# First loads split over two queues, and a result product as two 64-row halves in two banks

**Trace summary.** The page is one execution under the profiler, slowest core; times in us unless marked ns, Lnnn a source line. Parts: engine busy times, 40 slices in busy tenths (PEclk is TensorE's granted clock), DMA queues, the critical chain, the costliest instruction groups (busy, mean ns, idle before and its releaser), DMA issues.

```text
span 1369.4 us, 23882 instructions
## 1 busy us (share of the span) xinstructions
PE 1118.6 (82%) x7504; PEld 873.7 (64%) x7504; DVE 926.5 (68%) x4028; ACT 643.9 (47%) x1605; POOL 454.9 (33%) x411
## 2 busy tenths in 40 slices
PE   2059999999986895899999656798898889989876
PEld 1036777777765563666666435687787778878865
DVE  2025666666664896788888523687779788879972
ACT  0014444444433687456565345454554455446431
POOL 1003343443343674111112422243434343434421
PEclk9989999999998798899999776799999999999987
DMA  3402222221000000000000010000000000000000
GB/s 107 117 19 57 67 75 67 63 76 48 1 1 1 0 1 0 1 1 0 0 0 1 28 44 1 1 5 6 3 6 3 6 4 6 3 6 3 7 7 5
DMA packets 20888, 28.97 MB, mean 21 GB/s; under 512 B 3759, under 2 KB 20208, under 8 KB 20786
## 3 DMA queue, kind: packets, MB, share of 16 engines
q1 hardware_dynamic: 20786, 27.84, 6.9%
HBM read 26.01 MB, written 1.82 MB: 20 GB/s over the span
## 4 chain that ended last, share of the span: by engine, by line
PE 39%; issue 21%; DVE 19%; SPq 8%; POOL 7%; ACT 4%; DMA 1%; POOLq 0%; DVEq 0%; ACTq 0%
PE psum L1555 7%; PE psum L1551 5%; DVE work L1032 3%; PE psum L1782 3%; SPq L377 3%; POOL late L565 2%; DVE work L1139 2%; DVE late L1379 2%; PE psum L1667 2%; PE psum L1591 2%; DVE late L1367 2%; PE psum L1775 2%; DVE late L1299 2%; PE psum L1681 2%; PE psum L1715 2%
## 5 line engine op out<-in xcount | busy, mean ns | idle before, releaser
L1510 PE MATMUL psum<-a_wcat,work 128*121 128x258 f32 (+1 forms) x640 | 168.2, 400 | 30.5 <-DVE work L1139 30.5
L565 POOL TENSOR_TENSOR late<-late,kmask 96x648 f32<-96x648 f32 x88 | 116.1, 1330 | 171.6 <-ACT late L861 171.3
L1032 DVE SCALAR_TENSOR_TENSOR work<-psum,rstd,work 126x256 f32<-126x256 f32 x256 | 108.7, 479 | 89.5 <-PE psum L1555 89.4
L1510 PEld LDWEIGHTS psum<-a_wcat,work 128*121 128x121 f32 (+1 forms) x640 | 110.6, 187 | 70.1 <-issue 35.7
L1555 PE MATMUL psum<-work,late 128*126 128x256 f32 x512 | 128.1, 393 | 0.0
L1555 PEld LDWEIGHTS psum<-work,late 128*126 128x126 f32 x512 | 91.5, 189 | 32.8 <-issue 22.0
L694 ACT ACTIVATE work<-work 126x512 f32<-126x512 f32 x64 | 40.6, 634 | 151.2 <-DVE work L1032 151.2
L1782 PE MATMUL psum<-late 96*108 96x216 f32 x528 | 106.2, 351 | 0.0
L1782 PEld LDWEIGHTS psum<-late 96*108 96x108 f32 x528 | 92.2, 177 | 5.1
L471 POOL TENSOR_TENSOR y_mem<-work 126x512 f32<-126x512 f32 x32 | 40.5, 1267 | 147.3 <-DVE work L1064 147.3
L1379 DVE MATCH_REPLACE8 late<-late 108x36 f32<-108x36 f32 x528 | 87.8, 182 | 0.0
(11 more groups left out here) (219 smaller groups left out, 2739.6 us busy)
## 6 DMA issues: line engine op xcount, KB each, us to landing
late<-in_x SPq DMA_DIRECT2D x32, 346.5 KB
late<-in_x SPq DMA_DIRECT2D x32, 220.5 KB
late<-in_x SPq DMA_DIRECT2D x32, 110.2 KB
out<-late SPq DMA_DIRECT2D x22, 81.0 KB
work<-in_wqkv SPq DMA_DIRECT2D x2, 436.5 KB
y_mem<-in_a_w SPq DMA_DIRECT2D x1, 480.0 KB
y_mem<-in_pw SPq DMA_DIRECT2D x1, 480.0 KB
work<-in_wproj SPq DMA_DIRECT2D x2, 168.0 KB
```

The costliest lines, as they stand in the source:

```text
L565: nc.gpsimd.tensor_tensor(fr.kx[:, half, :].rearrange("p (i h t) -> p i h t", i=GI, h=6), keys.broadcast_to([HALF, GI, 6, T3]), kept.broad ...
L1032: last = nc.vector.scalar_tensor_tensor(out=z1[p % 2][0:NT1, 2 * c + i, 0:NW], in0=psum[0:NT1, 2 * i + h, at:at + NW], scalar=rstd1[b % 2] ...
L1510: last = nc.tensor.matmul(psum[0:st.nt, c, 0:columns], patches(st, xbuf[par], c, kk), st.wcat_all[0:rows, kk, 0:columns], start=(kk == 0), ...
```

**Starting point.**

| what | value |
|---|---|
| median of 3 runs | 1371.72 us (1367.24 to 1372.01) |
| the profiled execution: time, span | 1371.18 us, 1369.4 us |
| busy over the span: PE, DVE, ACT, POOL | 82%, 68%, 47%, 33% |
| mean granted TensorE clock | 0.926 |
| chain of waits, share of the span: PE, issue, DVE, queue of SP | 39%, 21%, 19%, 8% |
| result product L1591, 128 x 260, 128 records | 34.5 us busy, 392 ns each |
| image products L1551 (64 rows), L1555 (128 rows), 512 records each | 74.4 us and 128.1 us busy |
| VectorE's scaling L1032, 126 x 256, x256 | 108.7 us busy, 479 ns each |
| VectorE's division L1064, 126 x 512, x32 | 22.2 us busy, 693 ns each |
| one pair of images: three loads of 346.5, 220.5 and 110.2 KB | 677 KB |

**Reference program.**

```python
def _prm_exp(x, w):
    xd = jnp.sum(x * x, -1, keepdims=True) * 0.5
    return jnp.exp(jnp.einsum('btd,md->btm', x, w) - xd) / jnp.sqrt(jnp.float32(w.shape[0]))

def _performer(x, n1g, n1b, kqvw, kqvb, projw, projb, ..., wrand):     # EMB = 64, M = 32
    h = _ln(x, n1g, n1b)
    k, q, v = split(h @ kqvw + kqvb)
    kp, qp = _prm_exp(k, wrand), _prm_exp(q, wrand)
    D = jnp.einsum('btm,bm->bt', qp, jnp.sum(kp, 1))[..., None]
    kptv = jnp.einsum('btd,btm->bdm', v, kp)
    y = jnp.einsum('btm,bdm->btd', qp, kptv) / (D + 1e-08)
    y = v + (y @ projw + projb)
    ...                                        # layer norm, gelu MLP, residual

t = _unfold(x, 7, 4, 2)                        # 441 tokens of 147 values per image
t = _performer(t, *a1)
t = _unfold(image(t), 3, 2, 1)                 # 121 tokens of 576 values
t = _performer(t, *a2)
...
```

**Change tried.** ScalarE's queue issues the loads of the first four pairs, before its other work; SyncE issues the other pairs after both sets of weights. The second performer's weights are folded just ahead of the first image product, behind the six periods of statistics, and their folded part goes through bank 6 where it went through bank 5, which the statistics use. In the result product the block-diagonal right side now holds two copies of the factor side by side instead of four; the product is made by four matmuls of 64 rows and 130 columns (rows 0 to 63 for chunks 0 and 1 into bank 6, rows 64 to 127 for chunks 2 and 3 into bank 7), where there were two of 128 rows and 260 columns, one bank for each image. VectorE reads the sum columns through a reordered view, and divides in two operations, one for each bank.

```diff
--- before.py
+++ after.py
@@ -220,7 +220,7 @@
         yn1 = one_tile(P, G, EMB)
         kv1 = one_tile(EMB + 1, 2, NCH, M)
         qT1 = one_tile(P, 2, NT1)
-        mp1 = one_tile(P, 2, NCH * (EMB + 1))
+        mp1 = one_tile(P, 2, 2 * (EMB + 1))
         xd1 = sb("xd1", [P, G, 2])
         stat1 = sb("stat1", [P, NCH, 4 * BATCH])
         sqm1 = sb("sqm1", [P, NCH, 2 * BATCH])
@@ -229,8 +229,8 @@
         rstd1 = [sb(f"rstd1_{i}", [P, NCH, 2 * BATCH]) for i in range(2)]
         half1 = sb("half1", [P, NCH * 2 * BATCH])
         real3 = sb("real3", [P, 1])
-        den1 = sb("den1", [P, 2, NCH])
-        rec1 = sb("rec1", [P, 2, NCH])
+        den1 = sb("den1", [P, 2, 2, 2])
+        rec1 = sb("rec1", [P, 2, 2, 2])
         slots = late[:, 0:SLOTS * 3 * XW].rearrange("p (n u t) -> p n u t", n=SLOTS, u=3)
 
         square_tile = carver(xsqbuf)
@@ -366,17 +366,17 @@
                 return 4 * NPAIR
             return {"rstd": 2 * NBATCH, "kqsq": 2 * NPAIR, "xd": 2 * NPAIR, "w_set": 2, "taps": 0}.get(name, NPAIR)
 
-        def load_pair(sp, p):
+        def load_pair(eng, p):
 
             slot, to = slots[:, p % SLOTS, :, :], slot_in[p % 4]
             if p >= 4:
-                sp.wait_ge(to, 48 * (p // 4))
+                eng.wait_ge(to, 48 * (p // 4))
             if p >= SLOTS:
-                sp.wait_ge(k["main"], 4 * (p - SLOTS) + 4)
+                eng.wait_ge(k["main"], 4 * (p - SLOTS) + 4)
             src = a["x"][2 * p:2 * p + 2, :, :].rearrange("n p t -> p n t")
-            sp.dma_start(slot[0:2 * PIX, 0:2, 0:XCOLS], src).then_inc(to, 16)
-            sp.dma_start(slot[2 * PIX:P, 0:2, 0:T1], src[EMB:2 * PIX, :, S1:XCOLS]).then_inc(to, 16)
-            sp.dma_start(slot[:, 2, 0:T1], a["x"][2 * p:2 * p + 2, 0:EMB, S1:XCOLS]).then_inc(to, 16)
+            eng.dma_start(slot[0:2 * PIX, 0:2, 0:XCOLS], src).then_inc(to, 16)
+            eng.dma_start(slot[2 * PIX:P, 0:2, 0:T1], src[EMB:2 * PIX, :, S1:XCOLS]).then_inc(to, 16)
+            eng.dma_start(slot[:, 2, 0:T1], a["x"][2 * p:2 * p + 2, 0:EMB, S1:XCOLS]).then_inc(to, 16)
 
         def store_group(sp, j, par):
             sp.wait_ge(res_ready[par], j + 1)
@@ -398,9 +398,7 @@
                     sp.dma_start(dst[:, :], a[st.name + "_" + src]).then_inc(st.w_in, 16)
                 if st.stage == 1:
                     sp.wait_ge(zeroed, 1)
-                    for p in range(SLOTS):
-                        load_pair(sp, p)
-            for p in range(SLOTS, NPAIR):
+            for p in range(4, NPAIR):
                 load_pair(sp, p)
 
             sp.wait_ge(k["y"], NPAIR)
@@ -718,7 +716,7 @@
             act.wait_ge(k["mp"], p + 1)
             for c in range(NCH):
                 rows = slice(M * c, M * c + M)
-                last = nc.scalar.activation(mp1[rows, :, (EMB + 1) * c:(EMB + 1) * (c + 1)],
+                last = nc.scalar.activation(mp1[rows, :, (EMB + 1) * (c % 2):(EMB + 1) * (c % 2 + 1)],
                                             psum[rows, 4, MP1:MP1 + 2 * (EMB + 1)].rearrange("p (i e) -> p i e", i=2),
                                             ACT.Copy)
             last.then_inc(k["mp_copied"], 1)
@@ -823,6 +821,9 @@
 
         @block.scalar
         def _(act):
+            act.wait_ge(zeroed, 1)
+            for p in range(4):
+                load_pair(act, p)
             act.wait_ge(const_set, 1)
             act_one(act)
             act_mlp(act, one)
@@ -990,7 +991,7 @@
                 rows = st.kp if c < st.nk else P
                 dve.wait_ge(w["folded"], st.t0 + st.nk + 1)
                 dst = st.wcat[:, c, WK:WK + 2 * M] if c < st.nk else st.bias[:, WK:WK + 2 * M]
-                nc.vector.tensor_copy(dst, psum[0:rows, 5, 2 * M * c:2 * M * (c + 1)]).then_inc(w["folded_copied"], 1)
+                nc.vector.tensor_copy(dst, psum[0:rows, 6, 2 * M * c:2 * M * (c + 1)]).then_inc(w["folded_copied"], 1)
             nc.vector.tensor_scalar(st.w1c[:, :], st.w1[:, :], st.cols[:, 0:1], None, ALU.mult).then_inc(w["mlp_scaled"], 1)
             dve.wait_ge(w["mlp_summed"], c0)
             dve.wait_ge(w["mlp_scaled"], c0)
@@ -1053,17 +1054,19 @@
                                            op0=ALU.mult, op1=ALU.add).then_inc(k["arg"], 1)
 
         def dve_back1(dve, p):
-            yp = psum[0:NT1, 6:8, 0:NCH * (EMB + 1)].rearrange("p i (c e) -> p i c e", c=NCH)
+            yp = psum[0:NT1, 6:8, 0:NCH * (EMB + 1)].rearrange("p h (i c e) -> p h i c e", i=2, c=2)
             dve.wait_ge(k["yp"], p + 1)
-            nc.vector.tensor_scalar(den1[0:NT1, :, :], yp[:, :, :, EMB], 1e-8, None, ALU.add).then_inc(k["den"], 1)
+            nc.vector.tensor_scalar(den1[0:NT1, :, :, :], yp[:, :, :, :, EMB].rearrange("p h i c -> p h c i"), 1e-8, None, ALU.add).then_inc(k["den"], 1)
             dve.wait_ge(k["den"], p + 1)
-            nc.vector.reciprocal(rec1[0:NT1, :, :], den1[0:NT1, :, :]).then_inc(k["rec"], 1)
+            nc.vector.reciprocal(rec1[0:NT1, :, :, :], den1[0:NT1, :, :, :]).then_inc(k["rec"], 1)
             dve.wait_ge(k["rec"], p + 1)
             if p:
                 dve.wait_ge(k["y"], p)
-            nc.vector.tensor_tensor(yn1[0:NT1, :, :].rearrange("p (c i) e -> p i c e", i=2), yp[:, :, :, 0:EMB],
-                                    rec1[0:NT1, :, :].unsqueeze(3).broadcast_to([NT1, 2, NCH, EMB]), ALU.mult
-                                    ).then_inc(k["yn"], 1)
+            for h in range(2):
+                last = nc.vector.tensor_tensor(yn1[0:NT1, NCH * h:NCH * h + NCH, :].rearrange("p (c i) e -> p c i e", i=2),
+                                               yp[:, h, :, :, 0:EMB].rearrange("p i c e -> p c i e"),
+                                               rec1[0:NT1, h, :, :].unsqueeze(3).broadcast_to([NT1, 2, 2, EMB]), ALU.mult)
+            last.then_inc(k["yn"], 1)
 
         def dve_var1(dve, b):
             n = 2 * BATCH
@@ -1084,6 +1087,8 @@
 
         def dve_one(dve):
             for p in range(-AHEAD, NPAIR + 2):
+                if p == 0:
+                    dve_prepare(dve, two)
                 if 0 <= p < NPAIR:
                     dve_z1(dve, p, 0, 0)
                     dve_z1(dve, p, 0, 1)
@@ -1253,7 +1258,6 @@
             dve.wait_ge(const_set, 1)
             dve_prepare(dve, one)
             dve_set1(dve)
-            dve_prepare(dve, two)
             dve_one(dve)
             dve.wait_ge(zeroed, 2)
             dve_mlp(dve, one)
@@ -1489,7 +1493,7 @@
                 pe.wait_ge(w["turned_copied"], st.t0 + c + 1)
                 for s in range(2):
                     at = 2 * M * c + M * s
-                    last = nc.tensor.matmul(psum[0:rows, 5, at:at + M], turned[:, c, s * rows:(s + 1) * rows],
+                    last = nc.tensor.matmul(psum[0:rows, 6, at:at + M], turned[:, c, s * rows:(s + 1) * rows],
                                             st.wT[:, :], start=True, stop=True)
                 last.then_inc(w["folded"], 1)
             pe.wait_ge(w["mlp_scaled"], c0)
@@ -1587,14 +1591,21 @@
             pe.wait_ge(k["mp_copied"], p + 1)
             if p:
                 pe.wait_ge(k["yn"], p)
+            w = 2 * (EMB + 1)
             for i in range(2):
-                last = nc.tensor.matmul(psum[0:NT1, 6 + i, 0:NCH * (EMB + 1)], qT1[:, i, :], mp1[:, i, :],
-                                        start=True, stop=True)
+                for h in range(2):
+                    rows = slice(EMB * h, EMB * h + EMB)
+                    last = nc.tensor.matmul(psum[0:NT1, 6 + h, w * i:w * i + w], qT1[rows, i, :], mp1[rows, i, :],
+                                            start=True, stop=True, skip_group_check=True)
             last.then_inc(k["yp"], 1)
 
         def pe_one(pe):
             pe.wait_ge(k["w_set"], 2)
             for p in range(-AHEAD, NPAIR + 2):
+                if p == 0:
+                    pe_prepare(pe, two)
+                    pe.wait_ge(w["folded_copied"], one.nk + two.nk + 2)
+                    pe.wait_ge(w["mlp_set"], 2)
                 if 0 <= p < NPAIR:
                     pe_main1(pe, p, 0)
                 if 0 <= p - 2:
@@ -1697,9 +1708,6 @@
             pe.wait_ge(const_in, 32)
             pe.wait_ge(const_set, 1)
             pe_prepare(pe, one)
-            pe_prepare(pe, two)
-            pe.wait_ge(w["folded_copied"], one.nk + two.nk + 2)
-            pe.wait_ge(w["mlp_set"], 2)
             pe_one(pe)
             pe_mlp(pe, one)
             pe_performer(pe, two)
```

**Outcome.** Change in run time: -5.3%.

The changed kernel takes 1296.12 us (median of 4 runs, 1295.99 to 1304.18) against 1371.36 us: a ratio of 0.9472, 95% interval 0.9431 to 0.9513. It is faster by 75 us, 19 us more than forecast.

What follows compares the result with a forecast made beforehand. The prediction took late loads to bound the start, and the result product, capped by VectorE, to be on the steady part's chain: 1371.7 - 50 - 6 = 1315 us, between 1304 and 1330.

Steps and rivals of the forecast that it cites:

- 50 us at the start: Kernel start, before the first image product: two load queues and later preparation of the second weights save 50 us.
- 6 us in the steady part: Steady part: the result product in halves shortens each pair by about 0.2 us, 6 us over 32.
- the gain of a second queue: Loads at the start: one queue moved 103 GB/s with DMA engines 0.36 busy, so two should move more.
- the lower case: Start: if two queues moved no more, loads take 52 us, first image product near 69, 37 us saved.
- 0.2 us for each pair: Steady part: VectorE's 0.40 us idle ahead of the second half's scaling, less 0.17 for splitting the normalisation.
- the case in which they run one after another: Result product: half-row products don't overlap, 0.9 us more per pair, 28 us; part of a 1378 us no-gain path, slower 0.01.
- the 5% of clock in that case: Products: the broken stream costs 5% of clock over 303 us, 15 us; part of the 1378 us no-gain path, slower 0.01.

Runs made afterwards that it cites:

- the halves alone: Kernel before, with only the result product as two 64-row halves and its copy and division in two operations, loads as before: 1334.50 us, ratio 0.9722.

**Why the prediction was wrong: a stage that the sum left out.**

**The failing step: the sum ended with the first performer.** It had two terms, 50 us at the start and 6 us in the steady part, and took the later stages as unchanged because their code is. They took 29 of the 75 us: the last stage, attention and experts, went from 455.2 to 425.9 us. In the kernel before, VectorE stood still for about 3.8 us at the end of seven turns of its loop there (26.5 us in all), while the queue that brings instructions moved 49 packets in that stage; after, there is no such wait, and 11 packets (counted on to the end of the kernel). One such turn took 45.9 us against 41.5: 3.7 us of this is the wait, and the granted clock was 0.96 where it is 1.00 after. Without these 29 us the kernel would have taken about 1325 us. The change splits a division into two operations for each of 32 pairs, and this moves VectorE's last loop by 32 instructions.

**That the place of the loop is the cause was shown in both directions.** With 32 one-element memsets on VectorE (and a small tile for them) as its only edit, put where the engine waits for loads, the kernel before took 1341.5 us, 30 us less, 29 of them in the last stage (455.2 to 426.3). With 224 such memsets the changed kernel took 1328.6 us, and its last stage was back at 457.7 with 26.6 us of waits; with 64 it took 1293.1 and had none. The split of the loads alone, which starts the kernel 37 us earlier but adds no instruction to VectorE, left the last stage at 457.9. So neither the earlier start nor the new queue is the cause. The tiles in memory may lie elsewhere after each of these edits, and no run held them still; but the packets that come in every slow turn (five) and in no fast one carry instructions, which speaks against a cause there.

The Trainium skill, in "Runtime: NRT & Kernel Launch", section "Instruction fetch mechanics", says that most engines hold 512 instructions, refilled in blocks of 256; that the sequencer fetches ahead in order; and that a taken branch has to wait for a fetch when its target lies outside the window of two blocks. The trace agrees as to the wait behind the branch (3.55 us on the chain) and the repeated fetches (49 packets against 11). One turn of the loop has 286 instructions in the trace, more than a block, so by an estimate from the page's sizes it touches two blocks at most places and three at some, where a window of two would not hold it whole. The runs fit the 256 too: the bad place came back when the loop had moved by that many. They don't show it, since a rule that repeats every 64 or 128 instructions would fit the four places as well.

**The start: right mechanism, too large.** The prediction took 50 us, between 53 if the loads were never late and 37 if two queues moved no more than one. The first image product came 39.3 us earlier (106.5 to 67.2). The term that was mis-sized is the gain of a second queue: both together moved 129 GB/s over the first 55 us, where the one moved 109 in the same time. The 39.3 lies near the lower case, but not for its reason: more was moved, in an order that did not help. The first performer's weights were there at 16.5 us and not at 9.9. The statistics of the first batch need four pairs, and the fourth, issued by 22 us on ScalarE's queue, landed at 44.6 (at 37.2 before), after the fifth, which SyncE's queue had brought at 38.8. By 44.6 us 5.8 MB had been moved: 1.3 MB of constants and weights, and about 6.6 pairs. The queues are tied to each other as well: the loads of a pair wait for the pair four places ahead, so SyncE's queue began the seventh only at 32.7 us, when the third had landed, and the eighth at 44.6, when the fourth had. From 31 to 44.6 us both together moved only 78 GB/s. How much of the delay comes from this tie and how much from sharing the rate was not tried. The fold of the second weights took 11.9 us and not 15.8, which gave 4 us back.

**The steady part: the sum came out by luck, from other parts.** The prediction gave 0.2 us for each pair (0.40 us of idle time of VectorE, less 0.17 for dividing in two), 6 us over 32; the stage is 6.4 us shorter, and 6.3 with the halves alone. Three of four periods are 0.43 us shorter, not 0.2: the 0.40 us in which VectorE was idle went, as said, but the split costs 0.05 us from the first operation on the sums to the next reduction (1.05 to 1.10), not 0.17, and that first operation comes 0.07 us sooner behind the scaling of the first half (1.57 us after its start, not 1.64). The fourth period gains 0.03, and near the end three periods are 11.0 us long, where before one was 11.4; in them the image products of the first half run at a lower clock (in one of them 2.08 us for the 64-row products at a granted clock of 0.64, against 1.13 us at 1.00 in the next period). This takes back some 3 us. The halves do run side by side: eight half-row records hold TensorE 0.72 us (0.6 forecast) against 1.04 for the four records before, so the case in which they run one after another did not come. Its price of 0.9 us more per pair followed from no row: eight records of 130 columns have no more columns than the four of 260 before, which took 1.04 us. Of the 5% of clock in that case some 2 came: the granted clock over this stage is 0.95, and 0.97 before.

**What stays open.** Why the loop waits at some places and not at others: moved by 0 and by 256 instructions it waits, moved by 32 and by 96 it doesn't, and no other place was tried. The trace does not show where the loop lies among the blocks that are fetched.

**What to carry to other kernels.**

Where a loop's engine waits behind its branch for "issue", and the instruction queue moves packets in every turn, look at the place of the loop in that engine's program before its work: here 32 instructions ahead of it were worth 30 us, and nothing inside it was changed. When two kernels are compared whose instruction counts differ, check the stages that neither edit touches, and say how much of the difference is theirs; here a part worth 6 us showed 37. A second queue for loads is sized by the rate that both reach together (129 GB/s against 109 here) and by the order in which the loads land: the fifth pair came ahead of the fourth, which the kernel needed first.

**What was not expected of the hardware.**

A loop of 286 instructions waited about 3.8 us at the end of each of seven turns, 26.5 us in all, while five packets came in each turn on a queue that brings instructions, and 32 instructions ahead of it in the program took the waits and these packets away (1371.8 to 1341.5 us). A division of 256 columns costs 0.41 to 0.43 us, but two behind each other only 0.76 where one of 512 costs 0.69.
